# Contiguous stationary operands in a 32-expert loop, and the next expert's first layer moved into one run

## The chip, the cores and the metric

The kernel runs on one core of a Trainium2 chip. Each execution gives one number, the device time in microseconds (us), and a kernel is judged by the median over several executions. A profile of one execution comes with it; its span goes from the first to the last instruction, and the execution's own time is a little longer. The engines are called PE (TensorE's products), PEld (its loads of stationary operands, which overlap PE), DVE (VectorE), ACT (ScalarE), POOL (GpSimd) and SP (SyncE, which only issues transfers here).

## The reference

One layer of graph attention and one layer of 32 experts, of which each token uses two, on 1250 tokens of 768 channels:

```python
x = x + gnn(layernorm(x), W_fc, attn_l, attn_r, W_res, src, dst)   # 20000 edges, 12 heads of 64
xt = layernorm(x)
scores = softmax(xt @ gate_w.T)                  # 32 experts
topk_w, topk_idx = top_k(scores, 2)              # normalised over the two
h = gelu(einsum('nd,edh->enh', xt, W1) + b1)     # 768 -> 256, per expert
h = gelu(einsum('enh,ehg->eng', h, W2) + b2)     # 256 -> 256
z = einsum('eng,egb->enb', h, W3) + b3           # 256 -> 256
out_all = einsum('enb,ebo->eno', z, Wl) + bl     # 256 -> 768
x = x + sum over a token's two experts of topk_w * out_all
```

All of it is float32.

## The kernel before

The tokens stand in ten tiles of 128 rows. The kernel goes through them in stages, and in the span the stages stand as follows: the first norm and the projections up to about 60 us; the edges, in 157 tiles, up to 285; residual, second norm and gate, tile by tile, up to 347; the routing tables up to 371; the loop over the 32 experts up to 645; and a tail that adds the experts' outputs to the residual.

**The second norm.** The helper `norm` ends in one instruction on DVE (L606) that subtracts the mean and multiplies by the inverse deviation, 768 columns wide. For the second norm it writes a tile of `xg`, which is then written to memory (`h2_dram`), and which PE turns by six transposes for the gate. All of PE's transposes of this kind come from one helper, `transposes` (L1300), which puts them into the two banks of `duo`.

**An expert.** At most 128 tokens are taken per expert; what is beyond is done after the loop, and does not occur with these inputs. POOL gathers the rows of the normalised tokens from `h2_dram` into one of four `xg` buffers (L535). PE turns them (`turn`, six transposes), DVE copies one half of the result to `xgT` (L971) and ACT the other (L1233). Then come four layers on PE, always with 128 tokens as columns or rows: layer 1 (L1503, two halves m of six products, 768 to 256), Gelu on ACT (L1239); layer 2 (L1510, four products), Gelu on ACT (L1250); layer 3 (L1510 too), bias on DVE (L981, one instruction for each half of the 256 channels); layer 4 (L1536, four products of 384 columns, the weights of the layer moving and z stationary). The output is scaled by the token's weight, one half on ACT, one on DVE (L986), and POOL scatters it to `y` (L543). A float32 product or transpose in the code can be more than one instruction in the trace; the rows below count instructions.

**What the stationary operands look like.** In layers 1 to 3 the weights are the stationary operand. A weight matrix is loaded by one transfer on SP's queue (L403), of which each partition takes one contiguous piece: partition p holds the rows p x c to p x c + c - 1, c being 6 for W1 and 2 for the others. So one stationary operand of 128 columns is picked out of a row by the helper `chunks`, with a step: two elements for the 256 columns of a layer's output, six for the 768 columns of `xg` when it is turned. The row order of each weight matrix and the column order of what goes in match that way.

**The order.** Each engine runs its instructions in the order in which they are written, and waits at semaphores; four experts are written out, and the loop goes over the groups of four, with the first and the last group written out separately (`run`, L57). On PE one expert e is: the transposes of e+1, layer 2 of e, the first half of layer 1 of e+1, layer 3 of e, the second half of layer 1 of e+1, layer 4 of e. On DVE: the copy of e+1, the two bias additions, the scaling. On ACT: the copy of e+1, the two second Gelus of e, the two first Gelus of e+1, the scaling of e. SP loads all four matrices of the expert four further on as soon as layer 4 of e is done; POOL gathers the rows of e+4 when the transposes of e are done, then scatters the output of e.

## Time and profile before

| | us |
|---|---|
| median of three executions | 687.36 (686.48 to 688.14) |
| the profiled execution | 688.04 |
| its span | 686.3 |
| PE busy in the span | 596.7 (87%) |
| DVE busy | 393.3 (57%) |
| ACT, POOL busy | 214.2, 276.1 (31%, 40%) |
| DMA | 175.77 MB, 256 GB/s over the span |
| mean granted clock of TensorE | 0.911 |

The page cuts the span into 40 slices of 17.2 us and gives each engine's busy share in tenths, with the clock that TensorE was granted. The chain of waits follows what ended last back through whoever released it. A window counts busy time between two moments, and the timeline lists runs of like instructions: start, length up to the end of the last one, engine, line, operation, tiles, count, and in brackets the idle time ahead and who ended it. The start of the last instruction of a run lies one duration ahead of its end.

### The profile page before, as it was taken

How to read it: one execution, taken by the hardware profiler on the slowest of the kernel's cores; microseconds unless marked ns; L12 is line 12 of the kernel's file. 1: busy time of each engine (PE TensorE's matmuls, PEld its weight loads, DVE VectorE, ACT ScalarE, POOL GpSimd, SP SyncE). 2: the span in 40 equal slices, each digit the busy share in tenths (PEclk: the TensorE clock that was granted, in tenths of full speed). 3: DMA queues.
4: the chain of work that ended last, by engine and by line, in shares of the span. 5: the costliest groups of instructions: out<-in, count | busy, mean ns of one | idle time of the engine just before them, and what ended most of it. 6: DMA issues, size and time to landing. Idle time of an engine off the chain costs nothing.

```text
span 686.3 us, 9877 instructions
## 1 busy us (share of the span) xinstructions
PE 596.7 (87%) x3115; PEld 449.2 (65%) x3115; DVE 393.3 (57%) x843; ACT 214.2 (31%) x569; POOL 276.1 (40%) x357
## 2 busy tenths in 40 slices
PE   1863999899999999678837999999999999999763
PEld 0862555455555555468726988888888888888421
DVE  3896789598899999799774122222222222222188
ACT  0554246544333433012120333223232233232100
POOL 2305777777776773270012223332222223321141
PEclk9995899999999999978655899999999999999955
DMA  8865999988988895222351289998999888893196
GB/s 248 311 242 173 314 306 312 409 308 308 311 312 285 312 310 184 103 90 88 110 210 27 71 309 321 319 315 305 318 313 306 317 311 307 315 317 127 57 410 235
DMA packets 46584, 175.77 MB, mean 256 GB/s; under 512 B 10271, under 2 KB 10679, under 8 KB 46035
## 3 DMA queue, kind: packets, MB, share of 16 engines
q1 hardware_dynamic: 26707, 95.90, 39.6%
q0 software_dynamic: 17680, 79.05, 32.6%
q10 hardware_dynamic: 2160, 0.37, 0.3%
q8 instruction: 18, 0.29, 0.2%
q14 instruction: 19, 0.16, 0.1%
HBM read 160.64 MB, written 24.45 MB: 270 GB/s over the span
## 4 chain that ended last, share of the span: by engine, by line
PE 69%; DVE 14%; issue 5%; POOL 5%; DMA 4%; ACT 1%; ACTq 1%; DVEq 0%; SPq 0%; POOLq 0%
PE bank L1373 24%; PE bank L1503 14%; PE bank L1536 12%; PE bank L1510 9%; PE duo L1300 5%; POOL ring L505 4%; DVE bns L597 2%; DMA ring<-edge_rows,si 2%; PE bank L1449 2%; PE bank L1468 1%; DVE xs L1079 1%; DVE xs L962 1%; DVE xs L878 1%; DVE aggw L874 1%; DVE aggw L618 1%
## 5 line engine op out<-in xcount | busy, mean ns | idle before, releaser
L1373 PE MATMUL bank<-ring,ohr 128*128 128x390 f32 x628 | 210.7, 497 | 6.4 <-DVE ring L741 6.4
L505 POOL DMA_INDIRECT ring<-edge_rows,si x157 | 157.2, 1001 | 81.6 <-issue 46.0
L1373 PEld LDWEIGHTS bank<-ring,ohr 128*128 128x128 f32 x628 | 119.7, 192 | 92.8 <-issue 10.6
L741 DVE TENSOR_TENSOR ring<-ring,duo 128x780 f32<-128x780 f32 x157 | 147.1, 958 | 1.2 <-ACT duo L1153 1.2
L543 POOL DMA_INDIRECT y<-ring,so x32 | 32.7, 1023 | 171.9 <-DVE ring L986 124.4
L986 DVE TENSOR_SCALAR ring<-bank,slot_v 128x384 f32<-128x384 f32 x32 | 19.8, 618 | 116.9 <-PE bank L1536 116.9
L981 DVE TENSOR_SCALAR ring<-bank,bT 128x128 f32<-128x128 f32 x64 | 22.3, 351 | 83.7 <-PE bank L1510 80.6
L1300 PEld LDWEIGHTS duo<-ident,ring 128*128 128x128 f32 x312 | 50.7, 220 | 20.6 <-DVE ring L606 8.7
L1300 PE MATMUL duo<-ident,ring 128*128 128x128 f32 x312 | 54.6, 318 | 10.6 <-DVE ring L606 7.5
L1239 ACT ACTIVATE ring<-bank,bT 128x128 f32<-128x128 f32 x64 | 23.5, 367 | 103.1 <-PE bank L1503 103.1
L1503 PE MATMUL bank<-ring,aggw 128*128 128x128 f32 x384 | 54.2, 294 | 0.8 <-DVE ring L971 0.8
L1142 ACT ACTIVATE ohr<-iota_p,ndm 128x128 f32<-128x128 f16 x157 | 49.6, 387 | 6.5 <-DVE flags L706 6.5
L1503 PEld LDWEIGHTS bank<-ring,aggw 128*128 128x128 f32 x384 | 49.9, 205 | 2.4 <-issue 1.2
L1536 PE MATMUL bank<-aggw,ring 128*128 128x384 f32 x128 | 44.0, 487 | 0.4 <-DVE ring L981 0.4
L535 POOL DMA_INDIRECT ring<-h,gi x32 | 33.7, 1053 | 25.8 <-POOL gi L532 25.8
L1153 ACT ACTIVATE duo<-z 128x48 f32<-128x48 f32 (+1 forms) x40 | 8.5, 212 | 97.0 <-DVE z L736 96.9
L1510 PE MATMUL bank<-ring,aggw 128*128 128x128 f32 x256 | 35.5, 282 | 0.5 <-ACT ring L1250 0.5
L1481 PE MATMUL bank<-bln,hres 32*128 32x384 f32 x40 | 23.9, 759 | 12.4 <-DVE xs L962 10.1
L1233 ACT ACTIVATE ring<-duo 128x384 f32<-128x384 f32 x32 | 15.7, 490 | 58.3 <-PE duo L1300 58.3
L1510 PEld LDWEIGHTS bank<-ring,aggw 128*128 128x128 f32 x256 | 33.2, 198 | 0.9 <-ACT ring L1250 0.6
L753 DVE SCALAR_TENSOR_TENSOR aggw<-bank,m,aggw 128x390 f32 x56 | 30.9, 614 | 1.6 <-PE bank L1373 1.6
L1536 PEld LDWEIGHTS bank<-aggw,ring 128*128 128x128 f32 x128 | 23.1, 190 | 13.3 <-DVE ring L981 0.6
(201 smaller groups left out, 776.9 us busy)
## 6 DMA issues: line engine op xcount, KB each, us to landing
aggw<-in_L_ffn_W SPq DMA_DIRECT2D x16, 768.0 KB, 4.6
aggw<-in_L_ffn_Wl SPq DMA_DIRECT2D x16, 768.0 KB, 10.3
aggw<-in_L_ffn_W SPq DMA_DIRECT2D x32, 256.0 KB, 6.5
ring<-y SPq DMA_DIRECT2D x9, 768.0 KB, 10.4
ring<-in_L_ffn_W SPq DMA_DIRECT2D x8, 768.0 KB, 4.5
ring<-in_L_ffn_Wl SPq DMA_DIRECT2D x8, 768.0 KB, 9.8
hres<-in_L_ffn_W SPq DMA_DIRECT2D x8, 768.0 KB, 4.6
hres<-in_L_ffn_Wl SPq DMA_DIRECT2D x8, 768.0 KB, 10.3
```

Source lines behind the costliest of these rows:

```text
L505: g.indirect_dma_start(ring[:, j % SLOTS * FX:(j % SLOTS + 1) * FX], None, h_dram, bass.IndirectOffsetOnAxis(si[:, j:j + 1], 0), bounds_ch ...
L535: g.indirect_dma_start(xg[b], None, h2_dram, bass.IndirectOffsetOnAxis(gi[b][:, 0:1], 0), bounds_check=token_bound, oob_is_err=False).then ...
L543: g.indirect_dma_start(y_dram, bass.IndirectOffsetOnAxis(so[b][:, 0:1], 0), ys[b], None, bounds_check=row_bound, oob_is_err=False).then_in ...
L741: v.tensor_tensor(G[:, k, :, 1:DX], G[:, k, :, 1:DX], w.unsqueeze(2).broadcast_to([P, H, D1]), ALU.mult).then_inc(mult_done, 1)
L753: v.scalar_tensor_tensor(a, pair(g, i), m[:, g:g + 1], a, ALU.mult, ALU.add)\
L1142: a.activation(ohr[:, j % SLOTS, :], iota_p[:, :], ACT.Abs, bias=ndm[:, j:j + 1])\
L1300: ins = T.transpose(duo[:, c // 3, P * (c % 3):P * (c % 3) + P], tile(c), ident[:, :])
L1373: ins = T.matmul(pair(g, i), ohr[:, j % SLOTS, :], G[:, j % SLOTS, i * HH:(i + 1) * HH, 1:DX], start=(j == GROUPS[g]), stop=(j == GROUPS[g ...
L1481: ins = T.matmul(bias_bank(t, i), gmT[:, t * P:(t + 1) * P], bln[:, i * F // 2:(i + 1) * F // 2], start=True, stop=True)
L1503: ins = T.matmul(banks[m][:, 0:P], chunks(w1s[s][:, c, :], m), xgT[b][:, c, :], start=(c == 0), stop=(c == C6 - 1))
L1510: ins = T.matmul(banks[2 + m][:, 0:P], chunks(w[:, c, :], m), xin[:, c, :], start=(c == 0), stop=(c == HC - 1))
L1536: ins = T.matmul(banks[4 + i][:, 0:F // 2], hid[2][b][:, c, :], wls[s][:, c, i * F // 2:(i + 1) * F // 2], start=(c == 0), stop=(c == HC - 1))
```

## The change

**Operands.** A new helper, `part`, takes 128 neighbouring columns where `chunks` took every second or sixth. It replaces `chunks` in layers 1 to 3 (before the loop, in it and in the part after it for surplus tokens), in the transposes of `xg` and in one transpose of the bias tables. So that the same numbers meet, two layouts change. W2, W3 and Wl are loaded by `load_weight` so that partition p holds the rows p and 128 + p: two pieces per partition, of 1 KB for W2 and W3 and 3 KB for Wl, instead of one. W1 is loaded as before. And the last instruction of the second norm writes its row in another order: the column 6q + c goes to c x 128 + q, so six neighbouring results are written with a step of 128 elements (128x128x6 in the order of instructions below). This is also the order of `h2_dram` and of the gathered rows.

**Order.** On PE both halves of layer 1 of expert e+1 follow layer 2 of e, and the transposes of expert e+2 stand between layers 3 and 4 of e. The copy goes along: on DVE it stands behind the two bias additions, on ACT behind the first Gelus. Expert 1 is turned ahead of the loop. The tail is as before. Line numbers move: L1300 becomes L1310, L1503 L1513, L1510 L1520, L1536 L1546, L971 L979, L981 L987, L986 L994, L606 L613.

```diff
+        def part(a, c):
+            return a[:, c * P:(c + 1) * P]
+        def load_weight(tile, w_e, in_, c):
+            if c == C6:
+                return nc.sync.dma_start(tile.rearrange("p c m -> p (c m)"), w_e.rearrange("(p c) m -> p (c m)", p=P)).then_inc(in_, 16)
+            return nc.sync.dma_start(tile, w_e.rearrange("(c p) m -> p c m", p=P)).then_inc(in_, 16)
...
-                    sp.dma_start(tile[s].rearrange("p c m -> p (c m)"),
-                                 w_e.rearrange("(p c) m -> p (c m)", p=P)).then_inc(w_in[s], 16)
+                    load_weight(tile[s], w_e, w_in[s], tile[s].shape[1])
...
-                v.tensor_scalar(hout, xin, mv[:, 0:1], rstd[:, 0:1], ALU.subtract, ALU.mult).then_inc(done, 1)
+                v.tensor_scalar(hout, xin if len(hout.shape) == 2 else xin.rearrange("p (q c) -> p q c", c=C6),
+                                mv[:, 0:1], rstd[:, 0:1], ALU.subtract, ALU.mult).then_inc(done, 1)
...
-                norm(t, base[:, t], xg[t % 2], var2_ready, sd2_ready, h2_ready,
+                norm(t, base[:, t], xg[t % 2].rearrange("p (c q) -> p q c", c=C6), var2_ready, sd2_ready, h2_ready,
...
 (DVE)
-                    if not (last and s == WSLOTS - 1):
-                        turn(e + 1, 1 - b)
                     for m in range(HC):
                         dve.wait_ge(l3_done, e * 2 + (m + 1))
                         v.tensor_scalar(hid[2][b][:, m, :], banks[2 + m][:, 0:P], at_col(bT[:, 2, m, :], e),
                                         None, ALU.add).then_inc(z_ready, 1)
+                    if not (last and s >= WSLOTS - 2):
+                        turn(e + 2, b)
                     dve.wait_ge(l4_done, e + 1)
...
             turn(0, 0)
+            turn(1, 1)
...
 (ACT)
-                    if more:
-                        turn(e + 1, 1 - b)
...
                     if more:
                         gelu1(e + 1, 1 - b)
+                    if not (last and s >= WSLOTS - 2):
+                        turn(e + 2, b)
                     act.wait_ge(l4a_done, e + 1)
...
 (PE)
-                transposes(lambda c: chunks(xg[s], c), xg_turned)
+                transposes(lambda c: part(xg[s], c), xg_turned)
...
-                    ins = T.matmul(banks[m][:, 0:P], chunks(w1s[s][:, c, :], m), xgT[b][:, c, :],
+                    ins = T.matmul(banks[m][:, 0:P], part(w1s[s][:, c, :], m), xgT[b][:, c, :],
...
-                        ins = T.matmul(banks[2 + m][:, 0:P], chunks(w[:, c, :], m), xin[:, c, :],
+                        ins = T.matmul(banks[2 + m][:, 0:P], part(w[:, c, :], m), xin[:, c, :],
...
-                    if more:
-                        turn(e + 1, q1, s1)
                     pe.wait_ge(g1_ready, e * 2 + 2)
                     pe.wait_ge(z_ready, e * 2)
                     layer(w2s[s], hid[0][b], l2_done)
                     if more:
-                        layer1(e + 1, s1, 1 - b, 0, q1)
+                        for m in range(HC):
+                            layer1(e + 1, s1, 1 - b, m, q1)
                     pe.wait_ge(g2_ready, e * 2 + 2)
                     layer(w3s[s], hid[1][b], l3_done)
-                    if more:
-                        layer1(e + 1, s1, 1 - b, 1, q1)
+                    if not (last and s >= WSLOTS - 2):
+                        turn(e + 2, q2, s2)
                     pe.wait_ge(z_ready, e * 2 + 2)
...
             turn(0, 0, 0)
             for m in range(HC):
                 layer1(0, 0, 0, m, 0)
+            turn(1, 0, 1)
```

PE before, from the second expert to the beginning of the third (L1300 the transposes, L1503 layer 1, L1510 layers 2 and 3, L1536 layer 4; a count here is of products in the program):

```order
L1300 MATMUL duo<-ident,ring 128x128 x6
L1510 MATMUL bank<-ring 128x128 x4
L1503 MATMUL bank<-ring,hres 128x128 x6
L1510 MATMUL bank<-ring 128x128 x4
L1503 MATMUL bank<-ring,hres 128x128 x6
L1536 MATMUL bank<-ring 128x384 x4
L1300 MATMUL duo<-ident,ring 128x128 x6
L1510 MATMUL bank<-ring,hres 128x128 x4
```

PE now, the same expert and the beginning of the next:

```order
L1520 MATMUL bank<-ring 128x128 x4
L1513 MATMUL bank<-ring,hres 128x128 x12
L1520 MATMUL bank<-ring 128x128 x4
L1310 MATMUL duo<-ident,ring 128x128 x6
L1546 MATMUL bank<-ring 128x384 x4
L1520 MATMUL bank<-ring,hres 128x128 x4
```

Layer 1 is one row of twelve ahead of layer 3, and what stands between layers 3 and 4 are six transposes instead of six products of layer 1; layer 2 follows layer 4 at once.

DVE before, the first two experts (L971 the copy of turned rows, L981 the bias of layer 3, L986 the scaling of the output):

```order
L971 COPY ring<-duo 128x384 x2
L981 TENSOR_SCALAR ring<-bank,bT 128x128 x2
L986 TENSOR_SCALAR ring<-bank,slot_v 128x384
L971 COPY ring<-duo 128x384
L981 TENSOR_SCALAR ring<-bank,bT 128x128 x2
L986 TENSOR_SCALAR ring<-bank,slot_v 128x384
```

DVE now, the same two:

```order
L979 COPY ring<-duo 128x384 x2
L987 TENSOR_SCALAR ring<-bank,bT 128x128 x2
L979 COPY ring<-duo 128x384
L994 TENSOR_SCALAR ring<-bank,slot_v 128x384
L987 TENSOR_SCALAR ring<-bank,bT 128x128 x2
L979 COPY ring<-duo 128x384
L994 TENSOR_SCALAR ring<-bank,slot_v 128x384
```

The copy has moved from ahead of the bias additions to behind them, ahead of the scaling, and belongs to the expert after the next one.

## Rows read from the trace of the kernel before

**Rows 1.** The page, granted clock of TensorE in 40 slices, in tenths.

```profile
PEclk9995899999999999978655899999999999999955
```

**Rows 2.** Windows: length; busy PE, PEld, DVE, ACT, POOL; clock, DMA share, GB/s.

```profile
440.00:600.00 160.00, 160.00 (x1050) 138.19 (x1049) 36.41 (x78) 50.06 (x118) 47.68 (x77) 1.00 0.89 312
290.00:340.00 50.00, 37.76 (x251) 36.20 (x251) 45.45 (x112) 9.54 (x36) 14.40 (x9) 0.79 0.24 93
```

**Rows 3.** The chain of waits in the loop, in order of time: start, length, what.

```profile
512.72 2.58 PE bank L1536 x8
515.30 0.78 PE duo L1300 x6
516.08 0.94 PE bank L1510 x8
517.02 1.56 PE bank L1503 x12
518.59 0.94 PE bank L1510 x8
519.53 1.41 PE bank L1503 x12
```

**Rows 4.** Timeline, and one line's durations (min/median/max, ns): products with contiguous stationary operands.

```profile
26.80 0.82 PE L1300 MATMUL duo<-ident,ring 128*128 128x128 f32 x6
...
27.46 0.73 PE L1331 MATMUL bank<-bdx,hres 128*128 128x132 f32 x5
...
311.63 1.50 PE L1426 MATMUL bank<-bd,hres 128*128 128x128 f32 x12
...
L1426 PE MATMUL bank<-bd,hres x120: 273/276/422, 285.9 to 332.7; 128*128 128x128 f32 x120
```

**Rows 5.** Timeline of the loop: DVE's copy and layer 1's first half.

```profile
499.67 0.56 DVE L971 COPY ring<-duo 128x384 f32<-128x384 f32 x1
...
500.45 1.49 PEld L1503 LDWEIGHTS bank<-ring,aggw 128*128 128x128 f32 x12
```

**Rows 6.** Timeline: layer 3, bias, layer 4, inside the loop and at its end.

```profile
501.97 1.11 PE L1510 MATMUL bank<-ring,hres 128*128 128x128 f32 x8
...
502.76 0.82 DVE L981 TENSOR_SCALAR ring<-bank,bT 128x128 f32<-128x128 f32 x2 [2.54 <-PE bank L1510]
...
504.33 2.75 PE L1536 MATMUL bank<-hres,ring 128*128 128x384 f32 x8
...
640.89 0.82 DVE L981 TENSOR_SCALAR ring<-bank,bT 128x128 f32<-128x128 f32 x2 [1.51 <-PE bank L1510]
...
641.77 2.85 PE L1536 MATMUL bank<-aggw,ring 128*128 128x384 f32 x8 [0.44 <-DVE ring L981]
```

**Rows 7.** Timeline of the second norm; then DVE's groups: busy, mean ns | idle.

```profile
308.86 0.68 DVE L606 TENSOR_SCALAR ring<-xs,mv,rstd 128x768 f32<-128x768 f32 x1
...
310.66 0.96 DVE L878 SCALAR_TENSOR_TENSOR xs<-aggw,xs 128x768 f32<-128x768 f32 x1
...
L729 DVE TENSOR_TENSOR z<-sm,ring 128x48 f32<-128x48 f32 x39 | 9.5, 243 | 21.0 <-DMA ring<-edge_rows,si 20.4 <-ACT sm L1163 0.4
...
L736 DVE TENSOR_TENSOR z<-z,sm 128x48 f32<-128x48 f32 x39 | 7.9, 202 | 0.1
```

**Rows 8.** Queues: packets, MB, share; issues: KB, us to landing; a load and its use.

```profile
q1 hardware_dynamic: 26707, 95.90, 39.6%
...
q10 hardware_dynamic: 2160, 0.37, 0.3%
...
aggw<-in_L_ffn_Wl SPq DMA_DIRECT2D x16, 768.0 KB, 10.3
...
490.77 1.32 SPq L403 DMA_DIRECT2D aggw<-in_L_ffn_W  x3
...
492.23 0.35 SPq L403 DMA_DIRECT2D aggw<-in_L_ffn_Wl  x1
...
508.69 0.50 PE L1503 MATMUL bank<-ring,aggw 128*128 128x128 f32 x2
```

More of the change, by code:

```diff
@@ L366, in chunks @@
             return a.rearrange("p (q c) -> p c q", c=n)[:, c, :]
+        def part(a, c):
+            return a[:, c * P:(c + 1) * P]
+        def load_weight(tile, w_e, in_, c):
+            if c == C6:
+                return nc.sync.dma_start(tile.rearrange("p c m -> p (c m)"), w_e.rearrange("(p c) m -> p (c m)", p=P))                    .then_inc(in_, 16)
+            return nc.sync.dma_start(tile, w_e.rearrange("(c p) m -> p c m", p=P)).then_inc(in_, 16)
         @block.sync
@@ L428, in _ @@
                     for tile, w in ((w1s, W1), (w2s, W2), (w3s, W3), (wls, Wl)):
-                        sp.dma_start(tile[0].rearrange("p c m -> p (c m)"),
-                                     w[bass.ds(e, 1), :, :].squeeze(0)
-                                     .rearrange("(p c) m -> p (c m)", p=P)).then_inc(ex_in_w, 16)
+                        load_weight(tile[0], w[bass.ds(e, 1), :, :].squeeze(0), ex_in_w, tile[0].shape[1])
                 sp.wait_ge(extra_step, X0 + OT * XK + 1)
@@ L1261, in _ @@
             gelu1(0, 0)
+            turn(1, 1)
             run(act, NX // WSLOTS, group, first=True)
@@ L1322, in _ @@
                             n = (C6 + k * HC + c) * NX
-                            ins = T.transpose(banks[1][:, n:n + NX], chunks(bn[:, k, :], c), ident[0:NX, 0:NX])
+                            ins = T.transpose(banks[1][:, n:n + NX], part(bn[:, k, :], c), ident[0:NX, 0:NX])
                     ins.then_inc(small_turned, 1)
@@ L1435, in turn2 @@
                     pe.wait_ge(h2T_ready, 2 * t)
-                transposes(lambda c: chunks(xg[t % 2], c), h2_turned)
+                transposes(lambda c: part(xg[t % 2], c), h2_turned)
             residual(0)
@@ L1518, in group @@
                     q1, s1 = (q, s + 1) if s < WSLOTS - 1 else (q + 1, 0)
-                    if more:
-                        turn(e + 1, q1, s1)
+                    q2, s2 = (q, s + 2) if s < WSLOTS - 2 else (q + 1, s + 2 - WSLOTS)
                     pe.wait_ge(g1_ready, e * 2 + 2)
@@ L1556, in _ @@
                     pe.wait_ge(ex_in_x, j * 16 + 16)
-                    transposes(lambda c: chunks(xg[0], c), extra_step)
+                    transposes(lambda c: part(xg[0], c), extra_step)
                     pe.wait_ge(extra_step, n + 5)
@@ L1561, in _ @@
                         for c in range(C6):
-                            ins = T.matmul(banks[m][:, 0:P], chunks(w1s[0][:, c, :], m), xgT[0][:, c, :],
+                            ins = T.matmul(banks[m][:, 0:P], part(w1s[0][:, c, :], m), xgT[0][:, c, :],
                                            start=(c == 0), stop=(c == C6 - 1))
@@ L1568, in _ @@
                             for c in range(HC):
-                                ins = T.matmul(banks[2 + m][:, 0:P], chunks(w[:, c, :], m), hid[k][0][:, c, :],
+                                ins = T.matmul(banks[2 + m][:, 0:P], part(w[:, c, :], m), hid[k][0][:, c, :],
                                                start=(c == 0), stop=(c == HC - 1))
```

## The prediction

> **What bounds the kernel now.** I read the clock line of the page first: TensorE is granted full speed, 2.4 GHz, from the 24th to the 38th of the 40 slices [rows 1]. Those slices are the loop over the 32 experts. In a window inside it PE is busy 160.00 of 160.00 us, at a DMA share of 0.89, with DVE and ACT under a third [rows 2]. So the loop is bound by TensorE's instruction stream, with DMA close behind. The chain of waits then gives one expert piece by piece [rows 3]: six transposes 0.78, layer 2 0.94, half of layer 1 1.56, layer 3 0.94, the other half 1.41, layer 4 2.58; from 512.72 to 519.53 + 1.41 that is a period of 8.22 us. A float32 product counts as two instructions on PE, a transpose as one, so layers 2 and 3 are 8 each, layer 1 is 24, layer 4 is 8. Each piece is a row of instructions at an even pace: 0.94/8 and 1.41/12 = 0.1175 us for products of 128 columns, 0.78/6 = 0.130 for transposes, 2.58/8 = 0.3225 for the 384 columns of layer 4. The first half of layer 1 is 0.15 longer than the second although it holds the same work; that is the one hole in the stream.
>
> **Contiguous stationary operands.** The edit changes the step of layers 1 to 3 from two elements to one, and of the transposes from six to one. What does a contiguous one cost? The products of L1426 (128 columns, contiguous, full clock) take 1.50 for twelve; less one duration of 0.276, over eleven steps, 0.111 [rows 4]. The transposes of the first stage, contiguous too, go from 26.80 to 27.46, 0.110 each [rows 4]. I take 0.111. Layers 1 to 3 are 40 instructions, so 40 x 0.0065 = 0.26 us per expert. The ends: 0.109, should the products go a little faster than the transposes do, and 0.1175, nothing at all, should the step not be what makes 0.1175 of 0.111. The trace cannot separate step from stage, but the transposes, same instruction at step six, show 0.130 against 0.110, so I stay near 0.111. A rule speaks against this: the Trainium skill, Advanced Engine Details and Errata, section SBUF Cachelines, says that a stream keeps full speed as long as it hits each 16-byte line at least twice. By that rule a step of two floats is free, only the transposes would gain, and the sum below would be smaller by 40 x 0.0065 x 31 = 8 us; the trace's 0.1175 against 0.111 does not agree with it.
>
> **Layer 1 in one run.** In the old order the transposes of expert e+1 stand just ahead of layer 2 of e, and layer 1 of e+1 follows at once. DVE ends its copy of the turned rows at 499.67 + 0.56 = 500.23; the weight load of layer 1 starts at 500.45 [rows 5]. So the 0.15 is the wait for that copy. In the new order the copy was made a whole layer 4 and layer 2 earlier, and the hole closes: -0.15 per expert. Bounds: 0 and 0.15, and I take 0.15, for the second half, which waits for nothing new, shows no hole [rows 3].
>
> **The price of the move.** The second half of layer 1 stood between layer 3 and layer 4, 1.41 us that hid DVE's bias addition on the results of layer 3. Now only the next-but-one expert's six transposes stand there. Layer 3 starts at 501.97 and lasts 1.11, so its last instruction starts at 503.08 - 0.28 = 502.80; DVE's two additions end at 502.76 + 0.82 = 503.58, 0.78 later [rows 6]. The last expert, which has nothing between the two layers, shows how layer 4 comes out of this wait: DVE ends at 640.89 + 0.82 = 641.71, layer 4 starts at 641.77, 0.06 later, and its eight instructions take 2.85 in place of 2.75 [rows 6], 0.10 more. So layer 4 effectively begins 0.78 + 0.06 + 0.10 = 0.94 after the last start of layer 3. The transposes would let it begin after 7 x 0.11 = 0.77. PE waits 0.17 per expert; behind it stand layer 4 and all that follows, so the outputs, the scatter and the next load all come that much later. And **the faster transposes are worth nothing on the path**: DVE would be the last to arrive even at 0.130.
>
> What else moves is covered. The wait and register instructions ahead of layer 1 run early on PE's sequencer once nothing in them is late, as those ahead of layer 2 do now, where no hole shows. The gathers run four experts ahead, and a transpose that comes one layer 4 earlier still finds its rows; on POOL the gather of e+4 waits for the transposes of e, which come sooner, and stands ahead of the scatter of e as before. On ACT the copy now stands behind both first Gelus and ahead of the first half of the output, which comes half a layer 4 later; on DVE it stands behind the additions, so it cannot delay them, and is followed by the second half of the output, which waits for all of layer 4 (2.58). Next in line behind the copy is layer 1, a layer 2 after that.
>
> New period: layer 4 2.58, then 8 + 24 + 7 = 39 steps at 0.111 = 4.33, then 0.94, together 7.85 to 7.86 against 8.22: **-0.36 per expert**. Over 31 periods 11.2 us. With 0.109 it is 7.77 and 13.9; with no gain from contiguity 8.10 and 3.7.
>
> **The second norm.** DVE now writes each normalised row with a step of 128 floats. L606 takes 0.68 for 768 elements [rows 7]. No instruction of this kernel writes like that. The nearest row reads so: L729 takes its 48 elements from a step of 66 floats and needs 243 ns against 202 for L736, which is contiguous, 0.85 ns per element [rows 7]. If a write costs the same, 768 x 0.85 = 0.65 us per tile; if it costs nothing, 0; I take half, 0.33, since L606 moves 768 elements in 0.68 where L878, with one input more, takes 0.96 [rows 7]: more than one goes at a time, and they would share the price. The Trainium skill, VectorE: DVE Perf Modes, section What auto-detection actually checks, says that the two-elements mode asks only for SBUF operands and an outer dimension that is even or equal, which holds for 128 x 6: by it nothing is lost and the sum below is 1.9 lower. Ten tiles make 3.3; DVE is busy 45.45 of 50 us there [rows 2], and I let 1.4 of the 4.55 us of idle time take some, so +1.9 us (0 to 5.1). The turned transposes of that stage may give back some tenths; I count none.
>
> **The weights' transfers.** W2, W3 and Wl now come in two pieces per partition, 1 KB, 1 KB and 3 KB: 3 x 128 = 384 packets more per expert, 24 per DMA engine. Two queues give a price: 39.6% of 16 x 686.3 us for 26707 packets and 95.90 MB, and 0.3% for 2160 and 0.37 MB [rows 8], which solves to about 8 ns per packet (5 to 10 with the rounding). So 0.19 us per engine and expert. It hides as long as the loads keep ahead: the load issued at 490.77 has its last part issued at 492.23, landing 10.3 later at 502.5, and is used at 508.69 [rows 8], 6.2 us to spare. The new order uses it 2 x 0.36 + 0.78 + 0.15 earlier, which leaves some 4.3.
>
> **Sum.** 688.04 (the profiled execution: span 686.3 and 1.7 around it) - 11.2 + 1.9 = 678.7. The median of the runs before is 687.36, 0.68 lower; so 678.0.
>
> **Rivals.** *DMA takes over in part.* One engine's work per expert, S, is at least the mean, 0.89 x 8.22 = 7.3, and at most 8.22, since the last engine is still at it when the next load is issued (502.5 against some 499) and yet falls no further behind. With the pieces it is 7.4 to 8.46, and the new period lies inside. 28 loads are made in the loop, so it costs 28 x (S - 7.86) - 4.3: nothing up to 8.01, 3.8 at 8.15. For it: the loop already moves 312 GB/s; against: in it the share is 0.89, not 1. Time 680.5 to 685. *Everything at its best*: pace 0.109 and strided writes free: 688.04 - 13.9 - 0.7 = 673.4, up to 676. *The step is not the cause of the pace*: the weights load at step two as fast as side by side, and 0.1175 belongs to this stage with its busy DMA. The period is then 8.10, and -3.7 + 1.9 gives 686.2, on the median 685.6; for it speaks that no row shows both steps in one stage, against it the transposes. The rule of the Trainium skill on lines would have it so. *Slower.* The same queues at the end of their range: S from 8.40 on gives back all of 11.2 - 1.9 and 0.2% besides; at 8.45 the stall is 28 x 0.59 - 4.3 = 12.2, and the time 690. PE would then show waits for the weights in every late expert.
>
> **How the numbers follow.** Forecast (676 to 680.5) 0.45; best case 0.20; DMA in part 0.22; step without effect 0.07; slower 0.06. The range 673.8 to 685.0 leaves out the slower case, half of the step case and a sliver of the best. A difference of 0.2%, 1.4 us, is about what runs of this kernel can tell from none: faster (under 686.0) takes the first three and half of the step case, 0.88; same takes the rest of it and a little of DMA, 0.06; slower 0.06.
>
> **What would show it.** Right: eight layer-2 instructions in 0.89, twenty-four of layer 1 in one row of 2.67, layer 4 idle 0.17 on DVE's addition (about 5 us in all among the waits), no wait of PE on the weights' DMA, a period of 7.86. The norm's write shows at once whether it takes 0.68, 1.0 or 1.3. Wrong: a pace still at 0.1175 says that the step was not it; a wait ahead of layer 1 with a growing lag says DMA; layer 4 idle much longer than 0.17 says that I mis-sized DVE's reply.

## The result, and the profile after

The changed kernel takes 677.22 us (median of four executions, 676.41 to 678.10) against 687.41 before: ratio 0.9853, interval 0.9835 to 0.9870. The profiled execution took 678.10, its span 676.3, 9.94 us less than the span before. A difference of 0.2% is what runs of this kernel can tell from none, and this is seven times that. The forecast was 678.0.

Where the 9.94 went, by the first and last starts of lines in the two timelines. "Layer 4 to layer 4" is the start of layer 4 of the first expert to that of the last one, 31 periods:

| stretch | before | after | difference |
|---|---|---|---|
| start to the first write of the second norm | 293.09 | 291.82 | -1.27 |
| first to last write of the second norm | 45.36 | 49.45 | +4.09 |
| from there to the first layer 1 | 39.32 | 39.21 | -0.11 |
| first layer 1 to first layer 4 | 11.33 | 10.56 | -0.77 |
| layer 4 to layer 4 | 252.67 | 241.22 | -11.45 |
| last layer 4 to the end | 44.51 | 44.08 | -0.43 |

The loop first: the chain of waits after, in order of time (start, length, what), to be held against [rows 3]:

```profile
501.03 2.75 PE bank L1546 x8
503.78 0.89 PE bank L1520 x8
504.67 2.68 PE bank L1513 x24
507.35 0.89 PE bank L1520 x8
508.24 0.66 PE duo L1310 x6
508.90 2.75 PE bank L1546 x8
```

From layer 4 to layer 4 it is 7.87, against 8.22. Layers 2 and 3 went from 0.94 to 0.89 each, layer 1 from 1.56 + 1.41 = 2.97 to 2.68 in one row, the transposes from 0.78 to 0.66; layer 4 went from 2.58 to 2.75. Twenty-four instructions in 2.68 are a pace of 0.112, eight in 0.89 are 0.111.

What makes layer 4 longer stands in the timeline of one expert after (start, length to the end of the last, engine, line): layer 3, DVE's two additions, layer 4.

```profile
499.32 1.06 PE L1520 MATMUL bank<-ring,hres 128*128 128x128 f32 x8
...
500.09 0.79 DVE L987 TENSOR_SCALAR ring<-bank,bT 128x128 f32<-128x128 f32 x2 [3.41 <-PE bank L1520]
...
500.93 2.85 PE L1546 MATMUL bank<-hres,ring 128*128 128x384 f32 x8
```

An instruction of layer 3 lasts 0.275 in this trace, so the last one starts at 500.38 - 0.275 = 500.105; DVE ends at 500.88, 0.775 later; layer 4 starts 0.05 after that and takes 2.85, as the last expert's did in [rows 6].

The first group of four experts, whose numbers are constants in the program, has a period of its own. The same chain there:

```profile
391.20 2.63 PE bank L1546 x8
393.84 0.89 PE bank L1520 x8
394.73 2.68 PE bank L1513 x24
397.41 0.89 PE bank L1520 x8
398.30 0.66 PE duo L1310 x6
398.96 2.63 PE bank L1546 x8
```

Here it is 398.96 - 391.20 = 7.76, with 2.63 instead of 2.75 in layer 4 and nothing else different.

The stage of the second norm: one line's durations (min/median/max in ns, first and last start), then the window that answers to [rows 2] (length; busy PE, PEld, DVE, ACT, POOL; clock, DMA share, GB/s).

```profile
L613 DVE TENSOR_SCALAR ring<-xs,mv,rstd x10: 1106/1139/1529, 291.8 to 341.3; 128x768 f32<-128x768 f32 x10
...
290.00:340.00 50.00, 41.98 (x246) 40.97 (x246) 45.36 (x101) 8.52 (x32) 13.78 (x8) 0.69 0.22 86
...
430.00:590.00 160.00, 159.96 (x1089) 134.98 (x1089) 38.17 (x82) 51.94 (x122) 49.51 (x81) 1.00 0.93 326
```

The write takes 1.11 to 1.15 in the seven later tiles, 0.68 before: 0.45 more. The granted clock in the window is 0.69, where [rows 2] has 0.79; its two levels are 0.50 (1.2 GHz) and 1.00 (2.4 GHz), and what lies between is a mean over time. The third line is the loop: PE still busy throughout, at full clock, and the DMA share has gone from 0.89 to 0.93 at 326 GB/s.

### The profile page after: what moved, and what is told of

It reads as the page before. It is cut to its first block, busy times and chain, and to the rows that moved or that the text cites. A ratio compares the mean times of both kernels' runs of the same rounds, so it can differ in the third digit from the quotient of the medians.

```text
span 676.3 us, 9876 instructions
## 1 busy us (share of the span) xinstructions
PE 590.9 (87%) x3115; PEld 442.0 (65%) x3115; DVE 397.2 (59%) x843; ACT 214.4 (32%) x569; POOL 276.9 (41%) x357
## 3 DMA queue, kind: packets, MB, share of 16 engines
q1 hardware_dynamic: 38995, 95.90, 40.2%
## 4 chain that ended last, share of the span: by engine, by line
PE 69%; DVE 14%; issue 5%; POOL 5%; DMA 4%; ACT 1%; ACTq 1%; DVEq 0%; SPq 0%; POOLq 0%
PE bank L1383 24%; PE bank L1513 13%; PE bank L1546 13%; PE bank L1520 8%; PE duo L1310 5%; POOL ring L512 4%; DVE bns L604 2%; DMA ring<-edge_rows,si 2%; PE bank L1459 2%; PE bank L1478 1%; DVE xs L1088 1%; DVE xs L970 1%; DVE aggw L882 1%; DVE xs L886 1%; PE bank L1436 1%
## 5 line engine op out<-in xcount | busy, mean ns | idle before, releaser
L987 DVE TENSOR_SCALAR ring<-bank,bT 128x128 f32<-128x128 f32 x64 | 22.4, 350 | 109.2 <-PE bank L1520 106.3
L994 DVE TENSOR_SCALAR ring<-bank,slot_v 128x384 f32<-128x384 f32 x32 | 19.8, 618 | 74.8 <-PE bank L1546 74.8
L1310 PE MATMUL duo<-ident,ring 128*128 128x128 f32 x312 | 50.6, 306 | 9.6 <-DVE ring L613 6.5
L1310 PEld LDWEIGHTS duo<-ident,ring 128*128 128x128 f32 x312 | 41.9, 163 | 12.3 <-DVE ring L613 7.8
L1513 PE MATMUL bank<-ring,aggw 128*128 128x128 f32 x384 | 47.4, 282 | 0.9 <-DVE ring L979 0.9
L1513 PEld LDWEIGHTS bank<-ring,aggw 128*128 128x128 f32 x384 | 46.0, 199 | 1.2 <-issue 1.2
L1546 PE MATMUL bank<-aggw,ring 128*128 128x384 f32 x128 | 45.4, 498 | 0.4 <-DVE ring L987 0.4
L1248 ACT ACTIVATE ring<-bank,bT 128x128 f32<-128x128 f32 x64 | 23.5, 368 | 63.8 <-PE bank L1513 63.8
L1257 ACT ACTIVATE ring<-bank,bT 128x128 f32<-128x128 f32 x64 | 23.5, 368 | 37.5 <-PE bank L1520 35.0
L1520 PEld LDWEIGHTS bank<-ring,aggw 128*128 128x128 f32 x256 | 32.3, 192 | 4.7 <-ACT ring L1257 0.6
L1520 PE MATMUL bank<-ring,aggw 128*128 128x128 f32 x256 | 33.9, 276 | 0.5 <-ACT ring L1257 0.5
L1546 PEld LDWEIGHTS bank<-aggw,ring 128*128 128x128 f32 x128 | 23.0, 189 | 15.1 <-DVE ring L987 0.6
```

Source lines behind the costliest of these rows:

```text
L1310: ins = T.transpose(duo[:, c // 3, P * (c % 3):P * (c % 3) + P], tile(c), ident[:, :])
L1513: ins = T.matmul(banks[m][:, 0:P], part(w1s[s][:, c, :], m), xgT[b][:, c, :], start=(c == 0), stop=(c == C6 - 1))
L1520: ins = T.matmul(banks[2 + m][:, 0:P], part(w[:, c, :], m), xin[:, c, :], start=(c == 0), stop=(c == HC - 1))
L1546: ins = T.matmul(banks[4 + i][:, 0:F // 2], hid[2][b][:, c, :], wls[s][:, c, i * F // 2:(i + 1) * F // 2], start=(c == 0), stop=(c == HC - 1))
```

## The experiments

All runs in one table. The ratio is to the kernel before on the same chip; the period is that of the loop's middle; the stage runs from the first to the last write of the second norm, and its clock is the mean over exactly that time, so it can differ from that of the window from 290 to 340 above.

| kernel | median us | ratio, interval | period | norm's write | stage, its clock |
|---|---|---|---|---|---|
| before | 687.4 to 688.8 | 1 | 8.22 | 0.68 | 45.36, 0.80 |
| changed | 677.22 | 0.9853 (0.9835 to 0.9870) | 7.87 | 1.13 | 49.45, 0.68 |
| old order, contiguous | 678.51 | 0.9862 (0.9842 to 0.9881) | 7.90 to 8.00 | 1.12 | 49.44, 0.74 |
| new order, strided | 686.48 | 0.9973 (0.9961 to 0.9985) | 8.10 | 0.68 | 48.52, 0.69 |
| strided transposes, plain norm | 676.81 | 0.9843 (0.9823 to 0.9862) | 7.87 | 0.68 | 46.26, 0.76 |
| strided read in the norm | 677.55 | 0.9849 (0.9831 to 0.9867) | 7.87 | 0.98 | 48.20, 0.75 |
| W1 in six pieces | 676.46 | 0.9819 (0.9797 to 0.9842) | 7.87 | 0.68 | 46.19, 0.76 |
| turn in the middle | 672.15 | 0.9767 (0.9748 to 0.9787) | 7.70 | 1.15 | 48.17, 0.72 |
| all weights in one piece | 679.31 | 0.9863 (0.9836 to 0.9891) | 7.87 | 1.13 | 48.12, 0.72 |
| fixed bias | 674.74 | 0.9795 (0.9772 to 0.9817) | 7.76 | 1.13 | 48.05, 0.72 |
| turn in the middle, W1 in pieces | 669.92 | 0.9729 (0.9703 to 0.9756) | 7.70 | 0.68 | 45.33, 0.80 |
| turn in the middle, strided transposes | 675.69 | 0.9806 (0.9776 to 0.9835) | 7.855 | 0.68 | 46.33, 0.76 |
| before, profiled again | 691.43 (one) | | 8.22 | 0.68 | 48.68, 0.68 |
| new order, strided, again | 685.27 (one) | | 8.10 | 0.68 | 45.79, 0.81 |

**The two parts apart.** First the old order with contiguous operands; on DVE and ACT the copies go back with it.

```diff
+                    if more:
+                        turn(e + 1, q1, s1)
...
                     layer(w2s[s], hid[0][b], l2_done)
                     if more:
-                        for m in range(HC):
-                            layer1(e + 1, s1, 1 - b, m, q1)
+                        layer1(e + 1, s1, 1 - b, 0, q1)
...
                     layer(w3s[s], hid[1][b], l3_done)
-                    if not (last and s >= WSLOTS - 2):
-                        turn(e + 2, q2, s2)
+                    if more:
+                        layer1(e + 1, s1, 1 - b, 1, q1)
```

> Contiguous operands and the new layouts as in the changed kernel, but the old order of the loop. Theory (the order gives with one hand and takes with the other): a period of 2.58 + 0.66 + 0.885 + 1.33 + 0.885 + 1.33 = 7.67 plus the hole ahead of layer 1. The copy's reply does not get faster while layer 2 now covers 0.055 less of it, so the hole is 0.20 instead of 0.15 and the period 7.87, the same as the changed kernel's 7.87: time 677 (676 to 678.5). Rival (the closed hole is a gain of its own, 0.12 per expert or more): period 7.99 to 8.04, time 681 to 682.5.

Its chain of waits (L1308 transposes, L1518 layers 2 and 3, L1511 layer 1, L1544 layer 4):

```profile
505.30 0.89 PE bank L1518 x8
506.20 0.04 issue
506.23 1.60 PE bank L1511 x12
507.83 0.89 PE bank L1518 x8
508.73 1.34 PE bank L1511 x12
510.07 2.58 PE bank L1544 x8
512.65 0.65 PE duo L1308 x6
513.30 0.89 PE bank L1518 x8
514.20 1.54 PE bank L1511 x12
```

The first half of layer 1 (L1511) takes 1.54 and 1.60 + 0.04, the second 1.34: the hole has grown from 0.15 to 0.20 and 0.30, alternating. The period is 7.90 and 7.97 to 8.00 in turn, and layer 4 to layer 4 takes 243.69. Half of the periods come near the theory's 7.87, the other half near the rival's 7.99; what makes every second hole longer is not shown. So beside contiguous operands the order is worth 243.69 - 241.22 = 2.5 us in the loop.

Then the new order with everything else as before: `chunks` again, one piece per partition, the plain norm.

> The new order alone: strided operands, one piece per partition, the second norm written as before. Theory (the step makes the pace): 0.1175 for layers 1 to 3 as before, layer 4 free 0.94 after the last start of layer 3, so 2.58 + 0.94 + 2.82 + 0.82 + 0.94 = 8.10 per expert against 8.22; 0.12 x 31 = 3.8 less than before, no price at the norm: 683.5 (682.5 to 684.5), norm write 0.68. Rival (the pace came from the stage or from the order, not from the step): pace 0.111, period 7.87, time 673.

Its chain of waits:

```profile
503.32 0.80 PE duo L1310 x6
504.12 2.61 PE bank L1546 x8
506.72 0.93 PE bank L1520 x8
507.66 2.83 PE bank L1513 x24
510.48 0.94 PE bank L1520 x8
```

The period is 8.10 and layer 4 to layer 4 takes 248.81, 3.86 less than before: as expected, with the pace of 0.1175 still there (layers 2 and 3 in 0.94, layer 1 in 2.83). That refutes the rival that the pace came from the stage or the order: same order, a DMA share of 0.90 here and 0.93 in the changed kernel, two steps, two paces. (That the pieces of the weights do not make the difference is shown by the run with one piece, below.) The time, 686.48, missed its range: by the means of its 12 executions and 17 of before the kernel is only 1.9 faster, where 3.8 was expected. In the profiled execution the missing part stands in the table, a stage of 48.52 at a clock of 0.69 with writes of 0.68; for the other executions it is not shown.

The two together: alone, contiguity takes 252.67 - 243.69 = 8.98 from the loop and the order 3.86; both take 11.45, 1.4 less than the sum. In the old order contiguity also shortens the transposes on the path, by 0.12, though the hole behind them grows by 0.05 to 0.15. In the new order the transposes give up 0.80 - 0.66 = 0.14 and layer 4 takes as much back, 2.75 - 2.61, so only the pace is left.

**Is the order's new wait DVE's reply?** The bias of expert 0 for every expert, so that the operand's address is a constant:

```diff
-                        v.tensor_scalar(hid[2][b][:, m, :], banks[2 + m][:, 0:P], at_col(bT[:, 2, m, :], e),
+                        v.tensor_scalar(hid[2][b][:, m, :], banks[2 + m][:, 0:P], at_col(bT[:, 2, m, :], 0),
```

> The changed kernel, but DVE's addition on layer 3 takes the bias of expert 0 for every expert, so its operand's address is a constant; the biases of the other experts are left out. In the changed kernel DVE's second addition ends 0.776 after the last start of layer 3 in the 24 experts of the loop, and 0.664 in the eight whose number is a constant; the periods are 7.87 and 7.75. Theory (DVE's reply sets when layer 4 starts, and the address in a register makes it later): reply 0.66, layer 4 right behind the transposes, all periods 7.75, 24 x 0.11 = 2.7 less, time 674.5. Rival (the first and last group are faster because no or fewer loads run beside them): periods stay 7.87, time 677.

Its timeline, the same three lines as above for one expert in the middle of the loop:

```profile
505.68 1.06 PE L1520 MATMUL bank<-ring,aggw 128*128 128x128 f32 x8
...
506.32 0.80 DVE L987 TENSOR_SCALAR ring<-bank,bT 128x128 f32<-128x128 f32 x2 [3.19 <-PE bank L1520]
...
507.22 2.80 PE L1546 MATMUL bank<-aggw,ring 128*128 128x384 f32 x8
```

The last start of layer 3 is 505.68 + 1.06 - 0.275 = 506.465; DVE ends at 507.12, 0.655 later instead of 0.775. All periods are 7.76, layer 4 to layer 4 takes 238.45, 2.8 less. So layer 4 waits for DVE, and 0.11 of the wait came from the address in a register. In the kernel before, the second half of layer 1 hid this.

**Are the transposes free there?** The rows plain, the transposes strided (in the loop, for the gate and for surplus tokens), the rest as changed:

```diff
-                norm(t, base[:, t], xg[t % 2].rearrange("p (c q) -> p q c", c=C6), var2_ready, sd2_ready, h2_ready,
+                norm(t, base[:, t], xg[t % 2], var2_ready, sd2_ready, h2_ready,
...
-                transposes(lambda c: part(xg[s], c), xg_turned)
+                transposes(lambda c: chunks(xg[s], c), xg_turned)
```

> The changed kernel, with the second norm written plainly again (0.68 per tile) and the transposes of the rows strided again; layers 1 to 3 stay contiguous. Theory (the transposes lie under DVE's reply): period in the loop 7.87 as in the changed kernel, since 0.11 + 0.78 = 0.89 still ends before 0.94; only the seven periods of the first and last group, now 7.75, rise to about 7.87, 0.8 us in all. The norm stage gives back 4.0. Time 677.2 - 4.0 + 0.8 = 674.0 (673 to 675). Rival (the transposes are on the path): 0.12 x 31 = 3.7 more, time 677.

```profile
505.24 0.80 PE duo L1310 x6
506.04 2.60 PE bank L1546 x8
```

The loop did as expected: in its chain the transposes take 0.80 in place of 0.66 and layer 4 gets back 2.60 for 2.75, the period is 7.87. The time was not 674 but 676.81, close to the rival's 677; but the rival wanted its 3.7 in the loop, and from layer 4 to layer 4 it is only 0.44 more than in the changed kernel. Part of the miss is known: I had credited the whole 4.09 of the stage to the write, and the stage fell only to 46.26. The rest is not shown.

**Where do both waits go?** A third order: transposes between the halves of layer 1, and half of layer 1 left between layers 3 and 4. DVE copies ahead of the additions, ACT between the two first Gelus.

```diff
                     layer(w2s[s], hid[0][b], l2_done)
                     if more:
-                        for m in range(HC):
-                            layer1(e + 1, s1, 1 - b, m, q1)
+                        layer1(e + 1, s1, 1 - b, 0, q1)
+                    if not (last and s >= WSLOTS - 2):
+                        turn(e + 2, q2, s2)
                     layer(w3s[s], hid[1][b], l3_done)
-                    if not (last and s >= WSLOTS - 2):
-                        turn(e + 2, q2, s2)
+                    if more:
+                        layer1(e + 1, s1, 1 - b, 1, q1)
```

> The changed kernel with one more order: layer 2 of e, first half of layer 1 of e+1, transposes of e+2, layer 3 of e, second half of layer 1 of e+1, layer 4 of e; the copies and first Gelus in the same order. The transposes no longer stand ahead of a copy that is waited for, and half a layer 1 (1.33) covers DVE's reply on layer 3. Theory (order's two waits are all that is left beside the pace): period 2.58 + 0.885 + 1.33 + 0.66 + 0.885 + 1.33 = 7.67, 0.20 less in 24 periods and 0.08 in seven: 5.3 less, time 672 (671 to 673). Rival (DMA: work of the mean engine 7.32 per expert, of the slowest unknown, and this is its turn): period 7.75 to 7.87, PE waiting ahead of layer 1 with a growing lag, time 674 to 677.

Its chain of waits (L1312 transposes, L1522 layers 2 and 3, L1515 layer 1, L1549 layer 4):

```profile
502.19 1.34 PE bank L1515 x12
503.53 0.65 PE duo L1312 x6
504.19 0.89 PE bank L1522 x8
505.08 1.34 PE bank L1515 x12
506.42 2.58 PE bank L1549 x8
509.00 0.89 PE bank L1522 x8
```

Both halves take 1.34 and layer 4 2.58; the period is 7.70, layer 4 to layer 4 236.09, and the time 672.15, as expected. Nothing but the pace of the instructions is left, and DMA has not taken over: no wait of PE between 430 and 590 is put down to anything.

With strided transposes the same order shows what they cost when nothing covers them:

> The transposes between the halves of layer 1, with the rows in plain order and the transposes at step six; W1 in one piece. In the changed order a step of six cost nothing in the loop, under DVE's reply. Here nothing waits, so the same edit should show its full price: 6 x (0.130 - 0.110) = 0.12 per expert, period 7.82, loop 240, time 670 + 3.7 = 673.7 (672.5 to 675). Rival (transposes are free here too): period 7.70, 670.

The transposes take 0.81 instead of 0.65, the period is 7.855 (0.155 more, not 0.12), layer 4 to layer 4 takes 240.49, 4.4 more, and the time is 675.69, above the stated range. A step of six elements costs 26 ns per transpose here, under a wait nothing.

**The pieces and the DMA queues.** All weights in one piece per partition; the layers after the first then compute something else:

```diff
-            if c == C6:
+            if True:
                 return nc.sync.dma_start(tile.rearrange("p c m -> p (c m)"), w_e.rearrange("(p c) m -> p (c m)", p=P)).then_inc(in_, 16)
```

> The changed kernel with W2, W3 and Wl loaded in one piece per partition as before. Rows and columns then no longer match, so the layers after the first compute something else; the work is the same. Theory (the pieces are hidden): the DMA share falls from 0.93 to about 0.90, the period stays 7.87, time as the changed kernel, 677 (676 to 678). Rival (DMA already holds back a part): period below 7.8, time under 675.

Period 7.87, layer 4 to layer 4 241.23 against 241.22: the pieces are hidden to the last hundredth. (The time, 679.31, lies above the stated range; the loop has no part in that.) And the other way, W1 in pieces as well (`if False:` in the same place), with the norm and the gate's operands in plain order:

> The changed kernel, but W1 too comes with its rows split: six pieces of 1 KB per partition instead of one of 6 KB. Then no operand needs a permuted row: the second norm is written plainly (0.68), all transposes and products are contiguous, the result is the same. By the packets of the trace (46 ns for 1 KB, 234 for 6 KB) an engine gets 8 x (6 x 46 - 234) = 0.34 us more per expert. Theory A (pieces hide): period 7.87, the norm as in the kernel before, time 673 to 676. Theory B (the DMA queues take over): the mean share of 0.93 at 7.87 becomes 7.32 + 0.34 = 7.66 us of work for the average engine, and the slowest engine, of which no row tells the work, ends past 7.87: period 7.95 to 8.2, PE waiting for the weights, time 677 to 685. I hold B for a little likelier.

Layer 4 to layer 4 took 241.22 again; my leaning to the queues was wrong. (The time, 676.46, is just above the range of the theory.) The queue of the weights, in the kernel before [rows 8], after, and with W1 in pieces (packets, MB, share of 16 engines' span):

```profile
q1 hardware_dynamic: 38995, 95.90, 40.2%
```

```profile
q1 hardware_dynamic: 59475, 95.90, 41.0%
```

For the average engine that is 0.402 x 676.3 = 271.9 us against 0.396 x 686.3 = 271.8 before, with (38995 - 26707) / 16 = 768 packets more, and 0.410 x 674.7 = 276.6 with 2048 more than before. The 8 ns per packet of the forecast would have made 6 and 16 us of it; measured are 0.1 and 4.8, and 4.8 / 2048 is 2.3 ns. This is rough, since in a second profile of the kernel before (below) the queue has 0.397 x 689.6 = 273.8.

**The norm.** Reading with the step and writing side by side:

```diff
-                v.tensor_scalar(hout, xin if len(hout.shape) == 2 else xin.rearrange("p (q c) -> p q c", c=C6),
+                v.tensor_scalar(hout, xin if len(hout.shape) == 2 else xin.rearrange("p (q c) -> p c q", c=C6),
...
-                norm(t, base[:, t], xg[t % 2].rearrange("p (c q) -> p q c", c=C6), var2_ready, sd2_ready, h2_ready,
+                norm(t, base[:, t], xg[t % 2].rearrange("p (c q) -> p c q", c=C6), var2_ready, sd2_ready, h2_ready,
```

> The changed kernel with the loops of the second norm's last instruction exchanged: it reads with a step of six elements and writes side by side; the result is the same. If the read has the price of L729's (0.85 ns per element) it takes 0.68 + 0.65 = 1.33 and the time is 679; if a strided read costs what the strided write costs, 1.13 and 677; if only the write's 512-byte step costs, 0.68 and 673. I hold the read to be the dearer one (1.33), by L729.

```profile
L613 DVE TENSOR_SCALAR ring<-xs,mv,rstd x10: 962/978/1379, 291.6 to 339.8; 128x768 f32<-128x768 f32 x10
```

A read with a step costs 0.30, less than the write's 0.45, and far less than 0.65; I had it the wrong way round, and the mean of L729 was a poor guide. The time, 677.55, can't be told from the changed kernel's.

What of the 4.09 is the write? The two kernels profiled again:

> The kernel before, unchanged, for a second profile of the second norm's stage. In the first profile its ten tiles take 45.36 us from the first to the last write, the clock 0.79 from 290 to 340. Theory (the stage hangs on the granted clock of the execution): where the clock is lower, 0.70 to 0.75, the stage takes 46 to 48.5 with the same instructions. Rival (the stage takes 45.4 whenever the write is plain and the loop is the old one): 45.4 again, at whatever clock.

> The new order alone once more, for a second profile of the stage that took 48.52 there although its write is plain (0.68) and the granted clock was 0.69. Theory (the clock, not the change): at a clock of 0.75 to 0.8 the stage takes 45.4 to 46.5 and the execution 683.5 to 685. Rival (something of this kernel slows the stage): 48 again with the clock up.

First the kernel before, again, then the new order alone, again: the line's durations and starts, and the window from its first start to its last. Then the same window in the first profiles of the kernel before and of the changed one.

```profile
L606 DVE TENSOR_SCALAR ring<-xs,mv,rstd x10: 678/679/1089, 292.7 to 341.4; 128x768 f32<-128x768 f32 x10
...
292.71:341.39 48.68, 42.76 (x246) 41.20 (x246) 41.68 (x102) 8.87 (x33) 11.31 (x7) 0.68 0.19 74
```

```profile
L613 DVE TENSOR_SCALAR ring<-xs,mv,rstd x10: 678/679/1086, 293.1 to 338.9; 128x768 f32<-128x768 f32 x10
...
293.13:338.93 45.80, 37.36 (x246) 36.22 (x246) 41.68 (x103) 8.77 (x33) 11.30 (x7) 0.81 0.20 79
```

```profile
293.09:338.45 45.36, 36.76 (x246) 35.20 (x246) 41.67 (x102) 8.76 (x33) 11.31 (x7) 0.80 0.20 80
```

```profile
291.82:341.27 49.45, 41.98 (x246) 40.97 (x246) 45.08 (x103) 8.79 (x33) 11.96 (x7) 0.68 0.19 73
```

The same program, the same writes of 0.68, and a stage of 45.36 at a clock of 0.80 in one execution and 48.68 at 0.68 in another. The order alone moved from 48.52 at 0.69 to 45.79 at 0.81. So the changed kernel's 49.45 at 0.68 has to be held against 48.68 at 0.68: 0.77 more. DVE is busy 45.08 there against 41.68, and its idle time is 4.4 against 7.0: most of the longer writes went into idle time. Of the 4.09, then, about 0.8 are the write, and the other 3.3 went with the clock.

The other executions are less tidy. The plain ones at 0.76 took 46.26, 46.19 and 46.33, the permuted ones at 0.72 took 48.17, 48.12 and 48.05; between the plain ones at 0.76 and 0.69 a straight line gives 47.5 at 0.72, so 0.6 more (an estimate). One permuted execution took 49.44 at 0.74, some 2.5 above that line, and the read with a step 48.20 at 0.75, some 1.6 above it. Nor is it shown that the clock is a matter of the execution alone: all five permuted executions stand at 0.68 to 0.74, and six of the eight plain ones at 0.76 to 0.81, so the longer write may have a part in it. The medians, which hold both effects, leave room for that: the changed kernel against W1 in pieces, and the turn in the middle without and with W1 in pieces, have the same loop and differ by 0.0034 and 0.0038 in the ratio, 2.3 and 2.6 us, each by its interval uncertain by about 2.

**Both mends together:**

> Both mends together: the transposes between the halves of layer 1 as in the run with the turn in the middle (period 7.70), and W1 in six pieces per partition, so the second norm is written plainly and everything on PE stays contiguous. Theory (neither the pieces nor the norm's write touch the loop): period 7.70, loop 236 from the first to the last layer 4, second norm 0.68 and about 2 us less in its stage than with the permuted write: time 670 (669 to 671.5). Rival (at 7.70 the DMA queues, which hold 0.94 already and get 0.34 us per engine and expert more by the packets of the trace, take over): period 7.8 to 7.95, PE waiting for weights, 673 to 678.

Of this kernel, the chain of waits in the loop and the loop's window:

```profile
506.51 0.65 PE duo L1312 x6
507.17 0.89 PE bank L1522 x8
508.06 1.34 PE bank L1515 x12
509.40 2.58 PE bank L1549 x8
```

```profile
430.00:590.00 160.00, 160.00 (x1121) 137.75 (x1120) 39.43 (x84) 52.67 (x124) 51.07 (x83) 1.00 0.96 335
```

669.92, ratio 0.9729: by the ratios another 1.3% below the changed kernel, at a period of 7.70 and a DMA share of 0.96, with no wait of PE for weights.

## Why the prediction held, and where it did not

- **The loop.** -11.2 was forecast and -11.45 measured; each term came out near its size. The pace is 0.111 to 0.112 (0.111), the hole is gone (0.15), layer 4 pays 2.75 - 2.58 = 0.17 (0.17). Two small errors balanced: the last of the 31 periods, which holds no layer 1, gained nothing (5.79 before, 5.80 after), and the six with constant numbers gained some 0.46 instead of 0.36. That the step makes the pace is shown: the order alone kept 0.1175, the old order with contiguous operands has 0.111, in the same stage beside the same bytes of weights. The Trainium skill, Advanced Engine Details and Errata, section SBUF Cachelines, asks for at least two hits on a 16-byte line; read as in the prediction, by which a step of two floats costs nothing, it does not agree with these two paces. By that rule the loop would have gained 8 us less.
- **The price of the move.** The mechanism is shown by the fixed bias: the reply shrank by 0.12 and the period by 0.11. What I missed was that the reply depends on the addresses: I took 0.78 for all 31 periods, and where the expert's number is a constant the period is 7.76 and not 7.87.
- **Faster transposes worth nothing on the path:** shown by the strided transposes in the changed order (7.87) and by their contrast in the third order (7.855 against 7.70). They just fit: 0.80 + 2.60 is 3.40, and 0.66 + 2.75 is 3.41; where the expert's number is a constant and the reply shorter, the strided ones do cost 0.09 (7.85 against 7.76).
- **The sign that I named for the wait was a bad one.** I wanted 0.17 per expert, 5 us in all, among PE's waits. The list of waits of PE from 375 to 640 in the changed kernel (engine, line, who was waited for: us in all, times, longest) has this for layer 4:

```profile
PE bank L1546 <- DVE ring L987: 0.9, 2, 0.4
```

  These are the last two experts, which have no transposes there. In the others the last transpose, by its modelled end, still runs when layer 4 begins, so no idle time is listed; it is the chain that shows the wait, as a piece of layer 4 of 2.75.
- **The norm.** The write was mis-sized: 0.45 per tile, where I took 0.33 from bounds of 0 and 0.65, and of the three durations that I named as signs (0.68, 1.0, 1.3) the middle one was nearest, at 1.13. The Trainium skill, VectorE: DVE Perf Modes, section What auto-detection actually checks, names no step among the conditions of the mode that I weighed; read as in the prediction, by which nothing is lost, it does not agree with 0.68 and 1.13. On the path I took 1.9. At like clock it is 0.77, in the one pair that has it, so the idle time took more of it than I let it; in the profiled pair of the result the stage cost 4.09, because I had the clock of one execution of before as if it belonged to the kernel.
- **The sum came so close by luck.** The loop's part was foreseen for its reasons, the rest was not. The 2.2 us too much in the stage met 2.6 less that I had not counted: 1.27 ahead of the stage, where the edits hardly reach, 0.11 behind it, 0.77 between the first layer 1 and the first layer 4, 0.43 in the tail. Such stretches move without an edit: the two profiles of the order alone have the first write at 292.32 and 293.13, and from the last write to the first layer 1 they take 38.13 and 39.28.
- **DMA.** Both rivals on the queues are refuted: even at 7.70 and with 2048 more packets per engine PE waits for no load. The step that failed is the bound itself: I let the slowest engine's work reach 8.22 because a load was still landing when the next was issued, which says that a transfer ends late and not that an engine is full, and the runs put that work at about 7.70 or less with all pieces in it: with the turn in the middle and W1 in pieces Wl, the last of the four loads, lands 10.1 to 10.2 us after its issue by the median, where it took 9.8 to 10.3 before. The price per packet, 8 ns from two queues, came out at 0 to 2.3, roughly.

What stays open: why the clock in the norm's stage differs from one execution to the next, and whether the longer write has a part in it; why every second hole is longer in the old order with contiguous operands; and why the strided transposes cost 0.155 per expert in the third order and 0.12 in the old one.

## What to carry to other kernels

When a loop is one unbroken stream on one engine, count its instructions by pace and operand layout first: 40 instructions at 0.0065 less each, with the faster transposes, took 8.98 us from the loop by themselves, the new order 3.86. A reordering that closes a wait often opens another; look for what the moved work was hiding, and ask whether some third order leaves something behind both replies, as half a layer 1 did here for another 0.17 per expert. If two parts act on the same wait, don't add their gains, and before a stage's difference is put down to an edit, look at the granted clock over that stage itself, in more than one execution.

## What the runs showed of the hardware

- A DVE operand that is read at an address held in a register made the reply on layer 3 0.11 to 0.12 us later (0.775 against 0.655), though only the addition's operand changed.
- A product of 128 columns whose stationary operand has a step of two floats took 0.1175 us, with neighbouring columns 0.111 to 0.112; a transpose of 128 columns took 0.135 with a step of six and 0.109 with none (0.81 and 0.65 for six).
- The same DVE instruction on 128 x 768 floats took 0.68 us plain, 0.98 reading with a step of six floats and 1.13 writing with a step of 128.
- Splitting W1's 6 KB per partition into pieces of 1 KB, 1280 more packets per engine, took 276.6 - 271.9 = 4.7 us more of the average engine's time over the whole span and nothing of the loop's; two executions of one program differed by 2.0 in this.
- TensorE's granted clock in one stage was 0.80 in one execution of the same program and 0.68 in another, and the stage took 45.36 and 48.68, PE being busy for 36.76 and 42.76 of it; in the loop, where PE was busy with hardly a break, it was 1.00 (2.4 GHz) in every run.
